# Stacking the self queries over 32 rows: four row groups of TensorE into four PSUM banks

### Which function is being tuned?

```python
def _attn(x, ctx, wq, wk, wv, wo, bo, heads):
    ...
    sim = jnp.einsum('bhid,bhjd->bhij', q, k) * scale
    a = jax.nn.softmax(sim, axis=-1)
    out = jnp.einsum('bhij,bhjd->bhid', a, v)
    ...
h1 = _ln(x, n1_g, n1_b)
x = _attn(h1, h1, q1, k1, v1, o1_w, o1_b, heads) + x
h2 = _ln(x, n2_g, n2_b)
x = _attn(h2, context, q2, k2, v2, o2_w, o2_b, heads) + x
h3 = _ln(x, n3_g, n3_b)
proj = h3 @ ff_w1 + ff_b1
a, g = jnp.split(proj, 2, axis=-1)
return a * jax.nn.gelu(g, approximate=False) @ ff_w2 + ff_b2 + x
```

### Which lines change?

The uses `p2` to `p9` of the shared banks fall away; `p0` and `p1` stay for heads 0 to 3. Every matmul of the stacking now takes only the 32 rows that hold its two heads, and the matmuls of the row groups follow one another, each group into a bank of its own: two groups for heads 0 to 3, then two waves of four groups (heads 4 to 11 and 12 to 19) into banks 0 to 3. The second wave waits until the four banks of the first are copied out. The number of matmuls (60) and their columns (224) stay. VectorE copies the results of groups 0 and 2, ScalarE those of 1 and 3; `take_first_heads` and `take_picked` exist on both engines, alike (ScalarE's are shown).

```diff
-SELF_PICKS = H // 2
+ROW_GROUPS = 4
+PICK_BANKS = (0, 1, 2, 3)
+PICK_WAVES = [(3, 4), (4, 12)]
...
-DENSE = ["n00", "n01", "kq0", "kq1", "kq2", "v0", "v1", "p0", "p1", "p2", "p3", "p4", "p5", "p6", "p7", "p8", "p9",
+DENSE = ["n00", "n01", "kq0", "kq1", "kq2", "v0", "v1", "p0", "p1",
...
+def pick_bank_use(wave, r):
+
+    return wave * ROW_GROUPS + r
...
+        picks_ready, picks_used_dve, picks_used_act = sem("picks_ready"), sem("picks_used_dve"), sem("picks_used_act")
...
-                def stack_self_queries(j):
-
-                    use = f"p{j}"
-                    dense.wait_free(pe, use)
+                def pick_heads(groups, col_block, bank_of, finished):
+
+                    unit, cols = next((i, blocks.index(col_block) * T) for i, blocks in enumerate(KQ_BLOCKS) if col_block in blocks)
+                    pe.wait_ge(part2_done, UNIT[f"kq{unit}"] + 1)
+                    parts_u = parts[UNIT[f"kq{unit}"] % PART_SLOTS]
                     for hh in range(2):
-                        m, h = divmod(H + 2 * j + hh, BLOCK_HEADS)
-                        unit, cols = next((i, blocks.index(m) * T) for i, blocks in enumerate(KQ_BLOCKS) if m in blocks)
-                        pe.wait_ge(part2_done, UNIT[f"kq{unit}"] + 1)
                         for c in range(3):
-                            mm = pe.matmul(ps[0:STACK, dense.bank(use), hh * T:hh * T + T], pick[:, h, c],
-                                           parts[UNIT[f"kq{unit}"] % PART_SLOTS][:, c, cols:cols + T], start=c == 0, stop=c == 2)
-                    mm.then_inc(dense.ready, 1)
+                            for r in groups:
+                                rows = slice(32 * r, 32 * r + 32)
+                                mm = pe.matmul(ps[0:STACK, bank_of(r), hh * T:hh * T + T], pick[rows, 2 * r + hh, c],
+                                               parts_u[rows, c, cols:cols + T], start=c == 0, stop=c == 2)
+                                if hh == 1 and c == 2:
+                                    mm.then_inc(finished, 1)
+
+                def pick_first_heads():
+
+                    for use in ("p0", "p1"):
+                        dense.wait_free(pe, use)
+                    pick_heads((2, 3), 2, lambda r: dense.bank(f"p{r - 2}"), dense.ready)
+
+                def pick_wave(wave):
+
+                    if wave:
+                        pe.wait_ge(picks_used_dve, 2)
+                        pe.wait_ge(picks_used_act, 2)
+                    pick_heads(range(ROW_GROUPS), PICK_WAVES[wave][0], lambda r: PICK_BANKS[r], picks_ready)
...
-                for j in range(SELF_PICKS):
-                    stack_self_queries(j)
+                pick_first_heads()
+                for wave in range(len(PICK_WAVES)):
+                    pick_wave(wave)
                 pe.wait_ge(ctx_loaded[0], 32)
                 pe.wait_ge(wkv_loaded, 32)
                 context_keys(0, 0)
 
 
                 pe.wait_ge(stack1_loaded, 16 * len(RUNS))
-                for j in range(SELF_PICKS):
-                    dense.wait_used(pe, f"p{j}")
+                for use in ("p0", "p1"):
+                    dense.wait_used(pe, use)
+                pe.wait_ge(picks_used_dve, 4)
+                pe.wait_ge(picks_used_act, 4)
...
-                def take_self_queries(j):
+                def take_first_heads(j):
                     use = f"p{j}"
                     dense.wait_ready(act, use)
                     act.copy(qs[0][0:STACK, 2 * j:2 * j + 2, :], ps[0:STACK, dense.bank(use), 0:2 * T].rearrange("p (h t) -> p h t", h=2))\
                        .then_inc(dense.used_by(use), 1)
+
+                def take_picked(wave, r):
+
+                    act.wait_ge(picks_ready, pick_bank_use(wave, r) + 1)
+                    h = PICK_WAVES[wave][1] + 2 * r
+                    act.copy(qs[0][0:STACK, h:h + 2, :], ps[0:STACK, PICK_BANKS[r], 0:2 * T].rearrange("p (h t) -> p h t", h=2))\
+                       .then_inc(picks_used_act, 1)
...
-                for j in range(1, SELF_PICKS, 2):
-                    take_self_queries(j)
+                take_first_heads(1)
+                for wave in range(len(PICK_WAVES)):
+                    for r in (1, 3):
+                        take_picked(wave, r)
                 split(["c00", "c01", "c02", "c10"])
...
+                def take_picked(wave, r):
+
+                    dve.wait_ge(picks_ready, pick_bank_use(wave, r) + 1)
+                    h = PICK_WAVES[wave][1] + 2 * r
+                    dve.tensor_copy(qs[0][0:STACK, h:h + 2, :], ps[0:STACK, PICK_BANKS[r], 0:2 * T].rearrange("p (h t) -> p h t", h=2))\
+                       .then_inc(picks_used_dve, 1)
...
-                for j in range(0, SELF_PICKS, 2):
-                    take_self_queries(j)
+                take_first_heads(0)
+                for wave in range(len(PICK_WAVES)):
+                    for r in (0, 2):
+                        take_picked(wave, r)
                 part_rest("c00")
```

More of the change, by code:

```diff
@@ L923, in add_out, with take_first_heads @@
                     dve.tensor_tensor(ys[:, b], ps[0:N, ACC_BANKS[b], 0:D], x2b[:, b], ALU.add).then_inc(y_done, 1)
-                def take_self_queries(j):
+                def take_first_heads(j):
                     use = f"p{j}"
                     dense.wait_ready(dve, use)
-                    dve.tensor_copy(qs[0][0:STACK, 2 * j:2 * j + 2, :],
-                                    ps[0:STACK, dense.bank(use), 0:2 * T].rearrange("p (h t) -> p h t", h=2))\
+                    dve.tensor_copy(qs[0][0:STACK, 2 * j:2 * j + 2, :], ps[0:STACK, dense.bank(use), 0:2 * T].rearrange("p (h t) -> p h t", h=2))\
                        .then_inc(dense.used_by(use), 1)
+                def take_picked(wave, r):
[3 more added lines that the diff above has]
+                       .then_inc(picks_used_dve, 1)
                 dve.memset(ps[:, PV_BANK, 0:N], 0.0).then_inc(pv_cleared, 1)
```

### Where does the old version spend its time?

The page is one execution under the profiler, slowest core; times in us unless marked ns, Lnnn a source line. Parts: engine busy times, 40 slices in busy tenths (PEclk is TensorE's granted clock), DMA queues, the critical chain, the costliest instruction groups (busy, mean ns, idle before and its releaser), DMA issues.

```text
span 179.0 us, 3115 instructions; the slowest of 8 cores (172.5 to 179.0 us)
## 1 busy us (share of the span) xinstructions
PE 162.5 (91%) x1264; PEld 113.0 (63%) x1264; DVE 69.0 (39%) x165; ACT 52.8 (30%) x119; POOL 23.5 (13%) x35
## 2 busy tenths in 40 slices
PE   3699999199999999999899499999799999999993
PEld 2266578054543455467666498755599898689881
DVE  2841224145422314352686344865711053410111
ACT  0502334202242242212342257723455441001100
POOL 7610320201222200010200100000300042300000
PEclk9999999855555557999999659999999999999999
DMA  4999725600202499999998000000000000000002
GB/s 84 225 242 229 146 58 110 128 22 1 84 14 58 92 173 171 148 172 235 354 405 144 3 0 5 4 3 0 4 0 4 0 4 0 0 0 4 0 0 64
DMA packets 8221, 15.16 MB, mean 85 GB/s; under 512 B 2093, under 2 KB 6447, under 8 KB 7599
## 3 DMA queue, kind: packets, MB, share of 16 engines
q1 hardware_dynamic: 8208, 14.97, 37.0%
HBM read 12.70 MB, written 2.16 MB: 83 GB/s over the span
## 4 chain that ended last, share of the span: by engine, by line
PE 64%; issue 16%; DMA 8%; DVE 7%; POOL 2%; ACT 1%; SPq 1%; POOLq 0%
PE ps L345 32%; PE ps L502 6%; PE ps L354 6%; PE ps L413 4%; PE ps L428 4%; DMA k_stack<-k_scr 4%; PE ps L316 3%; DMA k_scr<-parts 3%; DVE z L834 2%; PE ps L372 2%; POOL rstd L1030 1%; PE ps L385 1%; PE ps L330 1%; DMA x<-in_x 1%; PE ps L322 1%
## 5 line engine op out<-in xcount | busy, mean ns | idle before, releaser
L883 DVE TENSOR_REDUCE mx<-ps 112x1 f32<-112x375 f32 (+2 forms) x44 | 25.4, 611 | 13.8 <-PE ps L385 8.0
L345 PE MATMUL ps<-hT,w_s 128*128 128x112 f32 (+1 forms) x240 | 30.4, 278 | 0.2 <-DVE k_stack L1005 0.2
L345 PEld LDWEIGHTS ps<-hT,w_s 128*128 128x128 f32 (+1 forms) x240 | 28.3, 191 | 1.7 <-DVE hT L842 0.5
L754 ACT ACTIVATE probs<-ps 125x448 f32<-125x448 f32 (+1 forms) x40 | 21.2, 543 | 16.6 <-PE ps L413 15.9
L413 PEld LDWEIGHTS ps<-q_stack,k_stack 98*125 98x125 bf16 (+1 forms) x160 | 15.5, 161 | 9.0 <-issue 7.6
L413 PE MATMUL ps<-q_stack,k_stack 98*125 98x112 bf16 (+1 forms) x160 | 18.5, 250 | 2.5 <-DMA q_stack<-nmrow 2.5
L1037 POOL TENSOR_TENSOR parts<-rest,parts 128x375 bf16<-128x375 f32 (+3 forms) x11 | 9.7, 881 | 61.7 <-ACT parts L712 54.4
L345 PE MATMUL ps<-ctxT,wkv_s 128*128 128x375 f32 (+1 forms) x24 | 17.1, 833 | 0.0
L385 PE MATMUL ps<-k_stack,q_stack 96*112 96x375 bf16 x40 | 12.3, 358 | 1.1 <-DVE mx L883 0.9
L706 ACT CAST parts<-ps 128x375 bf16<-128x375 f32 (+3 forms) x9 | 4.2, 464 | 30.7 <-PE ps L345 30.7
L428 PE MATMUL ps<-probs,v_s 125*17 125x112 f32 (+1 forms) x320 | 12.9, 280 | 0.0
(11 more groups left out here) (71 smaller groups left out, 181.5 us busy)
## 6 DMA issues: line engine op xcount, KB each, us to landing
w_s<-in_w SPq DMA_DIRECT2D x1, 2560.0 KB
w_s<-in_w SPq DMA_DIRECT2D x1, 1600.0 KB, 20.2
k_stack<-k_scr SPq DMA_DIRECT2D x2, 703.1 KB, 11.3
k_scr<-parts SPq DMA_DIRECT2D x12, 93.8 KB
k_stack<-k_scr SPq DMA_DIRECT2D x2, 468.8 KB, 13.4
wkq_s<-in_wkq SPq DMA_DIRECT2D x1, 640.0 KB, 6.0
wvo_s<-in_wvo SPq DMA_DIRECT2D x1, 640.0 KB
wqo_s<-in_wqo SPq DMA_DIRECT2D x1, 640.0 KB
```

Of the source, the lines that this page charges most:

```text
L345: mm = pe.matmul(ps[0:m, dense.bank(use), j * width:j * width + width], w[0:r, kt, w0:w0 + m], xT[0:r, kt], start=kt == 0, stop=kt == len( ...
L754: act.activation(probs[0:keys, i % (2 * JT), :], ps[0:keys, ST_BANKS[i % 2], 0:4 * N], ACT.Exp, scale=SCALE).then_inc(exp_done, 1)
L883: dve.tensor_reduce(dst, src, AX.X, ALU.max).then_inc(max_used, 1)
```

### How fast was the old version?

| what | value |
|---|---|
| time, median of 3 runs (lowest to highest) | 181.67 us (181.25 to 182.07) |
| span of the profiled execution, slowest core (core 7) | 179.0 us |
| spans of the eight cores | 172.5 to 179.0 us |
| busy: PE / PEld / DVE / ACT / POOL | 162.5 / 113.0 / 69.0 / 52.8 / 23.5 us |
| chain that ended last: PE / issue / DMA / DVE | 64% / 16% / 8% / 7% |
| PEclk in 40 slices | 9999999985555555557999999659999999999999 |

### What was predicted before the run?

The load of the self keys was taken to bound core 7; stacking falls from 5.95 us to 1.8 + 1.2 = 3.0, the 2.9 saved goes into the gap, gain zero: 181.8 us, between 179.8 and 184.3.

### What happened to the run time?

Change in run time: +2.4%.

| | before | changed |
|---|---|---|
| time, median (lowest to highest, 4 runs each) | 181.87 us (181.25 to 182.93) | 186.87 us (186.03 to 191.56) |
| ratio, 95% interval | | 1.024 (1.015 to 1.033) |
| spans of the profiled execution, cores 0 to 7 | 178.5, 176.7, 174.6, 177.6, 172.5, 178.8, 174.2, 179.0 | 176.6, 182.4, 174.4, 183.1, 189.4, 182.6, 173.4, 176.1 |
| PE / DVE / ACT busy on the slowest core | 162.5 / 69.0 / 52.8 us | 166.9 / 68.5 / 52.4 us |

The kernel is 2.4% slower (1.5 to 3.3% by the interval). The profiled execution of the changed kernel is the one of 191.56 us, in which core 4 alone ran at the low clock from 126 to 152 us, far behind the change; so core 4 is not read here, and the other seven cores are.

The account below looks back on a forecast made before the run.

Parts of the forecast that it names:

- What the change saves, and where it goes: Self-query stacking on core 7: 3.0 us for 5.95, the 2.9 us less going into the gap before the self maxima.
- That core 7 stands for the sum: Core 7, the slowest: the self-key load sets the time there, so the gain on the path ending last is zero.
- no change: Whole kernel: 181.8 us, since maxima on core 7 still start at 35.7 us; within half a per cent 0.46.
- the plain case: Late core 5, stacking at low clock with no gap behind: its self maxima could start some 2 to 4 us earlier.
- slower: Whole kernel: shortened, interrupted stacking no longer lifts the clock, time about 184.5 us; chance of slower 0.34.
- The risk that was named: Behind core 5's stacking: shortened and interrupted, it no longer lifts the clock; each 5 us at full clock would take 10.
- The price: Lost clock behind the stacking: two doubled 5 us stretches cost more than the stacking saves, time about 184.5 us.
- what comes through: Part of the late cores' 6 to 8 us delay that reaches the end: 2.7 us in the forecast's 184.5.
- Waits later on: TensorE's wait for the cross-score row maxima, 2.3 us on core 7, would swallow a small gain too.

### Why was the prediction wrong?

**The main cause.** The kernel takes 186.87 us instead of 181.87 because some of its cores lose full clock for the stage behind the stacking. In each profiled execution some cores are late: their projections run at half speed (thirty matmuls take 14.2 us on core 5 and 8.9 on core 7), and they reach the stacking at about 33 us instead of 24. On them the stacking had a second effect. Behind its 128-row bf16 matmuls the granted clock was at full speed, just ahead of the row maxima of the self scores. Behind matmuls over 32 rows it was not: on every late core read the first sixteen of these maxima took 1.74 us, the length at half clock, instead of 1.03, whether the row groups ran side by side or in turn. The kernel before with nothing but its matmuls cut to 32 rows takes 187.12 us instead of 180.82 (medians on the same chip), and the changed kernel with its matmuls widened to 128 rows again, its banks and waves kept, stands at 1.004 (0.998 to 1.009) of the kernel before. So in the changed kernel a late core runs some 20 us of self scores and context projections at half clock, core 5 from 40.6 us until past 60. It then issues the loads of the cross keys 5.2 us later and those of the weights 2.9 us later.

**What the change saves, and where it goes: right.** The forecast put the stacking at 3.0 us instead of 5.95 at full clock: 1.8 for the matmuls and 1.2 for the pause between the waves. On the early core 7 it measured 3.3 us, 2.1 for the matmuls and 1.20 for the pause. The gain was forecast to fall into the wait for the self keys on that core, and it did: the wait grew from 3.8 to 4.7 us. It grew by less than the 2.9 us forecast, mainly since in this execution the keys landed 1.4 us earlier (maxima at 34.28 instead of 35.71 us). The trace has 60 matmuls in 1.35 + 0.78 = 2.1 us instead of 5.95, 2.8 times as fast, with twelve of the sixty only two abreast. The Trainium skill, in "TensorE: Matmul & The Clock Gate", section "Why this matters for your kernels", states that matmuls over distinct row groups run concurrently, 3.07 times as fast for four of them with 512 columns each. The trace agrees in kind.

**That core 7 stands for the sum: wrong, and this is the step that failed.** The forecast read "no change" from core 7, the slowest before, where the stacking sits in front of a wait. For the late cores it took a gain of 2 to 4 us as the plain case, and gave "slower", the way in which they lose their clock, only 0.34. But the time is that of the slowest core, and it was enough that the late cores moved. In the profiled execution of the changed kernel the three late ones ended at 182.4 to 183.1 us, where the two late ones of before had ended at 174.6 and 178.8; the early ones that were read ended at 176.6 at most.

**The risk that was named: right in its place, wrong in its cause, too small in its size.** The forecast said that a shortened, interrupted stacking might no longer lift the clock of the late cores. Length and pauses are not it, so that this way came true is in part luck. With one part of three stacked by 128-row matmuls, twenty in 4.47 us, the clock rose and the time was 0.996 (0.991 to 1.001) of before. With the changed kernel's pause kept and its matmuls widened to 128 rows the clock rose too. With sixty 32-row matmuls in 6.28 us and no pause it fell from 1.00 to 0.50. The forecast looked at how long the matmuls take and never at how many rows they fill, though 128 to 32 rows was the change itself.

The price was put at about 184.5 us; the median is 186.87, the lowest run 186.03. The forecast had two stretches of 5 us doubled, 10 us more, less the 2 to 4 saved: 6 to 8 us of delay, of which its 184.5 lets 2.7 reach the end. On core 5 the self maxima started 1.9 us earlier, and the stretch from there to the issue of the cross-key loads grew from 17.9 us (42.48 to 60.40) to 25.1 us (40.57 to 65.64). That is a delay of 5.2 us, less than forecast, but 3.8 of it reached the end of the core. The term that was too small is what comes through.

**Waits later on did not swallow it.** The forecast noted that TensorE waits later for the row maxima of the cross scores, and that this wait would swallow a small gain. It did not swallow this loss, because its end moved as well: these maxima stand in the same queue behind the weight loads, which themselves start later (from 98 to 100 us the DMA engines of core 5 are busy for 0.19 of the time before and for all of it changed). The wait shrank from 9.9 to 6.3 us and still ended 3.5 us later (104.50 instead of 100.97).

**Busy, and yet at half clock.** In the kernel before cut to 32 rows, TensorE was busy for all of 34 to 38 us on core 5, and the granted clock went from 1.00 ahead of that to 0.50 in it. The Trainium skill, in "TensorE: Matmul & The Clock Gate", section "What's actually happening", states that the gate follows how busy the PE has been recently. Where the profile's busy time is meant, this case does not bear it out, and the measurement decides here.

Open: matmuls of 64 rows were not tried, so it is not shown whether the number of rows that are filled counts or the use of row groups as such. What leaves some cores at the low clock from the start was not looked into.

### What carries over to other kernels?

Before cutting the rows of TensorE's matmuls, look at the granted clock ahead of and behind them, on every core and not on the slowest alone: matmuls over all 128 rows may be what brings the clock up for the stage that follows. If such a stretch is shortened by row groups, the lift has to come from elsewhere: with 24 unused 128-row matmuls put among and behind the changed ones, the first sixteen row maxima of the self scores took 1.03 us again on a late core instead of 1.74, and the kernel took 182.46 us instead of 186.87.

That still is no gain over the kernel before (181.77 us on the same chip). The slowest cores were two late ones (179.2 and 179.8 us), on which the unused matmuls take up what the stacking saves: from its start to the maxima the late cores needed 8.1 to 10.0 us, and 8.5 to 9.8 in the kernel before. On two early cores the same fill did more than was looked for. They waited only 0.9 and 0.4 us for the self keys, their clock stayed at 1.00 until past 60 us, and they ended at 166.7 and 168.2 us; in the kernel before, every early core fell to 0.50 around that wait and ended at 172.5 to 179.0 us. That the fill alone did this is not shown, but a clock lost in a wait is worth looking at beside the clock of the stage before.

### What did the runs show of the hardware that was not expected?

A busy TensorE can lose its clock: in the kernel before with its stacking matmuls cut to 32 rows, the stacking began on core 5 at a granted clock of 1.00 and ended at 0.50, with TensorE busy for 5.87 of 6 us.

Busy float32 matmuls did not bring it up quickly either. On core 5 of the kernel before, a late one, TensorE was busy without a break through the projections in front of the stacking, still at the low clock (stretch, then busy PE, PEld, DVE, ACT, POOL, then PEclk, DMA share, GB/s):

```profile
24.00:28.00 4.00, 4.00 (x8) 1.99 (x8) 0.62 (x1) 1.10 (x2) 0.85 (x1) 0.50 0.09 19
28.00:32.00 4.00, 4.00 (x8) 1.53 (x7) 0.00 (x0) 0.43 (x1) 0.18 (x1) 0.50 0.81 157
```

The bf16 stacking that followed had it at 1.00 by 38 us. It is no rule: in the kernel before cut to 32 rows the same projections did end with a rise on core 5 (1.00 from 32 us on).

The recorded clock can be wrong for a whole core. Core 3 of the changed kernel, a late one, shows 1.00 for its first 90 us. Yet its first sixteen self maxima take the 1.74 us of the low clock, as on core 5 at 0.50, and not the 1.03 us of the full one; stretch and timeline:

```profile
40.00:44.00 4.00, 4.00 (x20) 2.08 (x19) 2.25 (x5) 0.98 (x2) 0.90 (x1) 1.00 0.09 24
```
```profile
41.14 1.74 PE L380 MATMUL ps<-k_stack,q_stack 96*112 96x112 bf16 x16
```

So the length of a known matmul is read beside the clock before a core's clock is believed.
